# Zero multiplications ahead of the first chunk, a third pair of key buffers in the last stage, and another order of the last sums

### What does this kernel compute?

```python
kv = x @ W.T                                   # K and V, 1024 columns each
scores = einsum('bqd,bkd->bqk', x, K) + causal_mask
x = layernorm(x + (x + softmax(scores) @ V))
x_prev = x shifted by one token
xr, xk = mu_r*x + (1-mu_r)*x_prev, mu_k*x + (1-mu_k)*x_prev
r = sigmoid(xr @ W_r)
k_act = square(relu(xk @ W_k))                 # "keys": written to ka, read back
y = layernorm(x + r * (k_act @ W_v))
```

### Which lines change?

Three things change. (1) VectorE, not GpSimd, writes the zeros buffer, as its first instruction; TensorE multiplies those zeros ten times into a bank that the next product overwrites, then starts the first chunk with its four high-by-high matmuls as soon as ScalarE has cast the two high halves, and adds the low halves after. (2) From unit 38 on, three pair buffers are used in turn instead of two; the third lies where a weight slot of the stage before was, so its first load waits for the last product of that stage (pe_m[3] at 16), and later loads wait for the unit three before. (3) After the last step VectorE makes the late sum of row group 14 before the early sum of group 15.

```diff
--- before.py
+++ after.py
@@ -106,7 +106,7 @@
           for b, offs in enumerate([[oD + 24 * KB, oC + 8 * KB, oC + 15 * KB, oC + 22 * KB],
                                     [oE, oE + 7 * KB, oB + 8 * KB, oB + 15 * KB]])]
 
-    TP = [at(f"TP{i}", [128, 1024], F32, o) for i, o in enumerate([oD + 4 * KB, oB, oB + 4 * KB])]
+    TP = [at(f"TP{i}", [128, 1024], F32, o) for i, o in enumerate([oD + 4 * KB, oB, oB + 4 * KB, oD + 16 * KB])]
     SU = [at(f"SU{i}", [128, 1024], F32, o) for i, o in enumerate([oX, oD])]
     SN = [at(f"SN{i}", [128, 512], F32, o) for i, o in enumerate([oE + 14 * KB, oC + 29 * KB, oD + 4 * KB])]
     OUT = [at(f"OUT{i}", [128, 512], F32, o) for i, o in enumerate([oD + 6 * KB, oB + 22 * KB, oST + 4 * STG_B])]
@@ -154,7 +154,7 @@
     st_w = {o: sem(f"st_w{o // KB}") for o in sorted(set(UNIT_AT))}
     ld_w = [sem(f"ld_w{i}") for i in range(3)]
     ld_wg = sem("ld_wg")
-    ld_t = [sem(f"ld_t{i}") for i in range(2)]
+    ld_t = [sem(f"ld_t{i}") for i in range(3)]
 
     ld_pt = [sem(f"ld_pt{i}") for i in range(3)]
     st_o = [sem(f"st_o{i}") for i in range(3)]
@@ -172,7 +172,7 @@
     v_c = {k: sem(f"v_c{k}") for k in (11, 22, 21, 12)}
     v_u = {k: sem(f"v_u{k}") for k in (2, 3, 4)}
     v_last = sem("v_last")
-    v_rm, v_y, v_init = sem("v_rm"), sem("v_y"), sem("v_init")
+    v_rm, v_y, v_init, v_zero = sem("v_rm"), sem("v_y"), sem("v_init"), sem("v_zero")
 
 
     a_st, a_p, a_pt, a_exp, a_xt = sem("a_st"), sem("a_p"), sem("a_pt"), sem("a_exp"), sem("a_xt")
@@ -181,7 +181,7 @@
     a_sm, a_nm, a_sq = sem("a_sm"), sem("a_nm"), sem("a_sq")
 
     g_rs, g_nb, g_s, g_add = sem("g_rs"), sem("g_nb"), sem("g_s"), sem("g_add")
-    g_step, g_zero = sem("g_step"), sem("g_zero")
+    g_step = sem("g_step")
 
 
 
@@ -380,15 +380,27 @@
 
         return 8 * (g // 4) + (3, 4, 7, 8)[g % 4]
 
+    def tp_at(x):
+
+        return 0 if x < 4 else 1 + x % 2 if x < 38 else (3, 1, 2)[(x - 38) % 3]
+
     def tp(x):
-        return TP[0] if x < 4 else TP[1 + x % 2]
+        return TP[tp_at(x)]
+
+    def keys_landed(wait, x):
+
+        wait(ld_t[tp_at(x) - 1], 32 * [tp_at(i) for i in range(32, x + 1)].count(tp_at(x)))
 
     def su(x):
         return SU[0] if x < 4 else SU[x % 2]
 
     def pair_free(wait, x):
 
-        if x >= 6:
+        if x >= 39:
+            wait(v_ac, 2 * (x - 2))
+        elif x == 38:
+            wait(pe_m[3], 16)
+        elif x >= 6:
             wait(v_ac, 2 * (x - 1))
         elif x >= 4:
             wait(pe_s, 40)
@@ -439,7 +451,7 @@
             t0 = (3 - b) * 512
             for e, c in enumerate((p + 4, p)):
                 sy.dma_start(out=tp(x)[:, e * 512:(e + 1) * 512],
-                             in_=ka_d[c * 128:(c + 1) * 128, t0:t0 + 512]).then_inc(ld_t[x % 2], 16)
+                             in_=ka_d[c * 128:(c + 1) * 128, t0:t0 + 512]).then_inc(ld_t[tp_at(x) - 1], 16)
 
         def store_out(o):
 
@@ -554,7 +566,7 @@
 
                 def refill(y):
 
-                    x = y + 4 if y + 4 < 32 else y + 2
+                    x = y + 4 if y + 4 < 32 else y + 2 if y < 36 else y + 3
                     if 32 <= x < 48 or y + 4 < 32:
                         if x == 8:
                             for i in range(2):
@@ -593,6 +605,8 @@
                     refill(y + 1)
                     store(4 * u + 3)
                 else:
+                    if t == 0:
+                        load_unit(38)
                     refill(y)
                     if t > 0:
                         store_rows(2 * t - 2)
@@ -642,7 +656,7 @@
             if x < 32:
                 gp.wait_ge(v_mx, 2 * x + 2)
             else:
-                gp.wait_ge(ld_t[x % 2], 32 * ((x - 32) // 2 + 1))
+                keys_landed(gp.wait_ge, x)
             if x < 5:
                 if x > 0:
                     gp.wait_ge(v_ac, 2 * x)
@@ -672,8 +686,7 @@
             gp.tensor_tensor(X1[g % NROW][:, c], X1[g % NROW][:, c], RR[g % NROW][:, c], op=ALU.add).then_inc(g_add, 1)
 
         gp.wait_ge(pe_p, 8)
-        gp.memset(ZERO, 0.0).then_inc(g_zero, 1)
-        gp.wait_ge(g_zero, 1)
+        gp.wait_ge(v_zero, 1)
         for i in range(2):
             dst = x1t_d[i * 512:(i + 1) * 512, 0:128].rearrange("(c p) s -> p c s", p=128)
             gp.dma_start(out=dst, in_=ZERO.rearrange("p (c s) -> p c s", s=128)).then_inc(st_zero, 16)
@@ -729,9 +742,24 @@
         def staged(n):
             te.wait_ge(v_st, plain(n))
 
+
+        warm = ZERO.bitcast(BF16)
+        te.wait_ge(v_zero, 1)
+        for _ in range(10):
+            te.matmul(PS[7], warm[:, 0:128], warm[:, 0:512], start=True, stop=True)
+        te.wait_ge(a_st, 2)
+        for j in range(4):
+            te.matmul(PS[j], WK[0][:, 0, j * 128:(j + 1) * 128], XP[0][0][:, 0, :], start=True, stop=False)
+        staged(1)
+        for j in range(4):
+            c = slice(j * 128, (j + 1) * 128)
+            te.matmul(PS[j], WK[0][:, 0, c], XP[0][1][:, 0, :], start=False, stop=False)
+            te.matmul(PS[j], WK[1][:, 0, c], XP[0][0][:, 0, :], start=False, stop=False)
         for cc in range(NCH):
             staged(3 * cc + 1)
             for j in range(8):
+                if cc == 0 and j < 4:
+                    continue
                 if j == 4:
                     staged(3 * cc + 2)
                 c = slice(j * 128, (j + 1) * 128)
@@ -960,6 +988,7 @@
             weight_1(u)
             weight_2(u)
 
+        ve.memset(ZERO, 0.0).then_inc(v_zero, 1)
         ve.memset(NEGH, -0.5)
         ve.memset(CONST0.ap(), 0.0).then_inc(v_init, 1)
         low_st(0, 34)
@@ -1209,9 +1238,9 @@
                     quarter(b, k + 3)
         x1 = X1[15 % NROW]
         ve.wait_ge(v_u[4], 24)
-        early(15, 1, SN[1])
         ve.wait_ge(pe_m[4], 24)
         late(14, 0, bank(23, 4)).then_inc(v_last, 1)
+        early(15, 1, SN[1])
         ve.wait_ge(pe_m[3], 24)
         step(late(15, 1, bank(23, 3)))
         step(ve.bn_stats(BN[:, 6:12], x1[:, 512:1024]))
@@ -1349,7 +1378,7 @@
             if x < 32:
                 sc.wait_ge(v_mx, 2 * x + 2)
             else:
-                sc.wait_ge(ld_t[x % 2], 32 * ((x - 32) // 2 + 1))
+                keys_landed(sc.wait_ge, x)
             sc.copy(flat(AC[b % 2][p][0], 0, 3), tp(x)[:, 0:768]).then_inc(a_ac, 1)
 
         def high_sums(x):
```

### What does the profiler show before the change?

One profiled execution on the slowest core, in us unless ns is written; L12 is line 12 of the kernel. 1 busy time (PEld: TensorE's weight loads), 2 busy tenths in 40 slices (PEclk: granted clock), 3 DMA queues, 4 the chain that ended last, 5 costly groups with the idle time before them and its releaser, 6 DMA issues.

```text
span 1167.4 us, 18333 instructions; the slowest of 8 cores (1157.3 to 1167.4 us)
## 1 busy us (share of the span) xinstructions
PE 1140.9 (98%) x6128; PEld 598.7 (51%) x6128; DVE 610.6 (52%) x906; ACT 448.2 (38%) x737; POOL 275.4 (24%) x355
## 2 busy tenths in 40 slices
PE   7999999999999999999999999999999999999996
PEld 3444444444444445454454557888874444444442
DVE  4635455642332233354432457876657665476864
ACT  4534233331221022223221334666564453245664
POOL 0000000000000011111111234533333333288872
PEclk9999999999999999999999999999999999999998
DMA  7635266652232142465947765766445553567661
GB/s 195 197 109 198 77 195 198 198 172 100 99 109 28 36 89 79 105 169 127 236 115 145 194 190 184 221 208 199 137 141 188 179 176 128 169 213 240 211 236 72
DMA packets 141932, 182.77 MB, mean 157 GB/s; under 512 B 44048, under 2 KB 95504, under 8 KB 141840
## 3 DMA queue, kind: packets, MB, share of 16 engines
q1 hardware_dynamic: 134512, 155.92, 45.4%
q0 software_dynamic: 7328, 25.69, 7.7%
HBM read 108.18 MB, written 64.49 MB: 148 GB/s over the span
## 4 chain that ended last, share of the span: by engine, by line
PE 84%; DMA 6%; POOL 3%; issue 2%; ACT 1%; DVE 1%; SPq 1%; POOLq 0%; DVEq 0%; ACTq 0%
PE ps L725 23%; PE ps L726 23%; PE ps L727 23%; DMA TP<-ka 3%; DMA PT<-PH 3%; PE ps L876 2%; PE ps L881 2%; PE ps L880 2%; PE ps L878 2%; PE ps L879 2%; PE ps L877 2%; PE ps L799 1%; POOL X L672 1%; POOL SU L657 1%; POOL SU L658 1%
## 5 line engine op out<-in xcount | busy, mean ns | idle before, releaser
L657 POOL TENSOR_TENSOR SU<-TP 128x256 f32<-128x256 f32 x48 | 39.6, 824 | 187.3 <-DVE TP L1056 134.9
L1117 DVE TENSOR_TENSOR OUT<-SN,ps 128x512 f32<-128x512 f32 x94 | 64.0, 681 | 35.4 <-PE ps L727 34.3
L625 POOL DMA_DIRECT2D Z<-xtok x16 | 8.9, 554 | 288.6 <-PE ps L727 287.7
L1117 DVE TENSOR_TENSOR SN<-SN,ps 128x512 f32<-128x512 f32 x72 | 49.2, 683 | 37.8 <-PE ps L727 36.8
L695 POOL DMA_DIRECT2D x1t<-XTS x32 | 24.4, 765 | 182.7 <-ACT XTS L1324 182.4
L1308 ACT ACTIVATE PROB<-ps,NEGM 128x512 f32<-128x512 f32 (+3 forms) x36 | 22.5, 630 | 99.7 <-DVE NEGM L1008 99.7
L1324 ACT COPY XTS<-ps 128x512 f32<-128x512 f32 x32 | 18.4, 584 | 88.3 <-PE ps L799 88.2
L905 DVE SCALAR_TENSOR_TENSOR PH<-PH,PROB 128x512 bf16<-128x512 bf16 (+3 forms) x36 | 21.8, 623 | 56.8 <-ACT PH L1318 56.7
L1432 ACT ACTIVATE OUT<-OUT 128x512 f32<-128x512 f32 x32 | 20.1, 627 | 64.7 <-DVE OUT L1117 64.7
L660 POOL TENSOR_TENSOR SU<-TP,SU 128x256 f32<-128x256 f32 x48 | 42.1, 876 | 8.0 <-POOL SU L659 1.3
L672 POOL TENSOR_TENSOR X<-X,RR 128x512 f32<-128x512 f32 x30 | 41.2, 1386 | 11.1 <-DVE RR L1159 11.0
(11 more groups left out here) (441 smaller groups left out, 3486.7 us busy)
## 6 DMA issues: line engine op xcount, KB each, us to landing
STG<-x1t SPq DMA_DIRECT2D x64, 256.5 KB, 4.6
STG<-x SPq DMA_DIRECT2D x56, 256.0 KB, 4.7
WA<-wc SPq DMA_DIRECT2D x28, 512.0 KB, 5.2
Z<-xtok POOLq DMA_DIRECT2D x16, 512.0 KB, 5.5
x<-Z POOLq DMA_DIRECT2D x16, 512.0 KB, 4.0
x1t<-XTS POOLq DMA_DIRECT2D x32, 256.0 KB, 3.0
ka<-OUT SPq DMA_DIRECT2D x32, 256.0 KB, 3.3
r<-OUT SPq DMA_DIRECT2D x32, 256.0 KB, 2.8
```

Source lines behind the costliest of these rows:

```text
L657: step(gp.tensor_tensor(s1, a21, a22, op=ALU.add))
L1117: ve.tensor_tensor(out, a, ps, op=ALU.add).then_inc(count, 1)
```

### How fast was the old version?

| what | value |
|---|---|
| time, median of 3 runs | 1165.01 us (1164.82 to 1165.49) |
| profiled execution: its own time | 1168.97 us |
| profiled execution: span of its slowest core (core 2) | 1167.4 us |
| spans of the 8 cores | 1157.3 to 1167.4 us |
| mean granted TensorE clock, by core | 0.995 to 0.997 |
| PE busy | 1140.9 us, 98% of the span, 6128 matmuls |
| VectorE (DVE), ScalarE (ACT), GpSimd (POOL) busy | 610.6, 448.2, 275.4 us |
| chain that ended last, share by engine | PE 84%, DMA 6%, POOL 3%, issue 2%, ACT 1%, DVE 1% |

### Did it help?

The kernel needs nearly the same time, 0.40% less.

Over 22 runs the changed kernel took 0.9960 of the time of the kernel before, 95% interval 0.9949 to 0.9972. On 1165.01 us that is 4.7 us less (3.3 to 5.9), about 1160.3 us. The profiled execution took 1166.28 us, the span of its slowest core (core 4) 1164.7 us, of the others 1153.7 to 1161.4 us.

A forecast was written before the change was run, and what follows sets the result against it. TensorE was taken to bound the start and through the last stage, a chain of small VectorE, ScalarE and GpSimd operations the last 12 us. Savings of 3.1 + 1.2 + 1.3 = 5.6 us gave 1159.4 us, between 1156.5 and 1162.3 us.

The forecast's parts named there:

- the start: First matmuls: ten zero matmuls and high halves first save about 3.1 us, from fewer slow steps and an earlier start.
- the third pair: Last stage: loads run one unit ahead, removing TensorE's 1.8 us wait for a split unit; 1.2 us of it counted.
- the end: After the last matmul: group 14's late sum goes sooner, only VectorE's own chain remains, about 1.3 us saved.
- zeros that bring up the clock: Start: zeros use up most of the half-speed stretch; some three of 14 slow steps remain, 11 x 0.21 = 2.3 us go.
- an earlier first product: Start: the high half of the weights is cast at 6.14 us, 0.9 us before the low half at 7.08 us.
- chunks land faster than TensorE eats them: Start: chunk loads keep ahead of TensorE, so the gain of about 3.1 us should hold.
- one landing of the first chunk, 6.1 us: Start: high half cast at 6.14 us; zeros should fill about 1.7 to 6.0 us, before data arrive.
- The way to a slower kernel that the prediction named: Third pair's first load holds the queue, GpSimd falls behind, TensorE waits some 9 us more in last stage: 1168 us; slower 0.03.
- the last normalisation waited for a root on GpSimd queued behind that of group 14: Tail: the normalisation at 1162.16 us waited for that root; without this, about 1.3 us are saved.

### Why was the prediction right in its total and wrong in its parts?

The prediction was 1159.4 us, a gain of 5.6 us; measured was a ratio of 0.9960 (0.9949 to 0.9972), 4.7 us, about 1160.3 us. The gain has one main source: VectorE's late sum of row group 14 (it uses a product of the last step) was put ahead of the early sum of group 15 (its products are there before), and the tail behind the last matmul fell from 12.05 to 9.92 us, by 2.1 us on every core. With that order alone undone the tail was 12.10 us again. The start brought 1.3 us and the third pair of buffers 0.7 us, as means of the eight cores; together 4.1 us. The 0.6 us from there to the measured 4.7 us lie inside its interval and were not traced further.

That the total came so near is in part luck: the start was put 1.8 us and the third pair 0.5 us too high, the end 0.8 us too low.

**The start was put at 3.1 us and gave 1.3 us.** (The two terms of that sum, 2.3 us by zeros that bring up the clock and 0.9 us by an earlier first product, make 3.2 us.) The mechanism was right as far as the products of K: they ended 2.3 us sooner (49.54 against 51.88 us in the mean), 0.8 us of it by the earlier first product and 1.5 us by pace. The step that failed is that chunks land faster than TensorE eats them, so that the gain would hold. It holds for the chunks that the products of K need (on core 5 those took 41.6 us from first to last, about as long as the products of V without a wait, 41.4 us). But the products of V need the banks, the accumulators in which K stands, and ScalarE and VectorE read those banks only after the 34th chunk, in program order; VectorE was done with that chunk at 45.7 to 49.9 us before and 47.6 to 49.7 us after. It came no sooner for the faster start: in the program the load of a chunk waits for VectorE, not for TensorE. Before, TensorE came later than that on every core and saw nothing, as on core 0 of the kernel before, where VectorE began with the first bank at 49.25 us and TensorE with V at 50.64 us, without a wait:

```profile
49.25 3.07 DVE L905 SCALAR_TENSOR_TENSOR K0L<-K0H,ps 128x512 bf16<-128x512 bf16 x5
...
50.64 0.38 PE L725 MATMUL ps<-WVH,XP0H 128*128 128x512 bf16 x1
```

After, on four of the eight cores TensorE came first. It waited up to 2.5 us, and on the core with that wait the granted clock then fell to its lower level for 3.4 us, which cost 1.7 us more. With the banks read after chunk 30 the wait was gone on all cores, and the second 512 tokens began 1.4 us sooner still (90.51 against 91.87 us). The zeros show it most sharply. Leaving them out of the changed kernel put the start of the second 512 tokens back by 0.2 us, less than the 0.7 us by which kernels with equal starts differ there; leaving them out where the banks are read early put it back by 1.9 us. So the zeros, priced at 2.3 us, gave next to nothing in the change as made: almost all that they earned was spent in the wait where TensorE passes from the banks of K to V. What the start did bring came mostly from the high halves put first: without zeros the second 512 tokens still began 1.1 us sooner than before.

**Ten zeros did not suit every core.** The prediction took one landing of the first chunk, 6.1 us, from one core. In the changed kernel the first real product began between 5.98 and 8.35 us. On cores 1, 3 and 5, where it was latest, the zeros had ended 1.9 to 2.4 us before it. On core 1 the clock rose at 5.6 us, fell back at 9.0 us and rose for good at 12.4 us; on core 3 it first rose at 14.3 us, and K ended at 52.84 us there, no sooner than before (52.28 us). On core 5, with a gap of 1.9 us, it stayed up from 6.7 us on. The length of the gap does not decide alone: after gaps of 1.97 us it stayed up on a core of the kernel with the banks read early and fell on a core of the one with two pairs. With 18 zeros, which run on until the chunk is there or nearly, it stayed up on all eight cores. The Trainium skill, in "TensorE: Matmul & The Clock Gate", section "What's actually happening", says that the throttled state is the default and that activity releases it; the traces agree, since on core 0 of the kernel with 18 zeros products of zeros alone brought the granted clock to 1.00 at 5.1 us, and its first real product began at 7.34 us.

**The third pair was put at 1.2 us and gave 0.7 us.** The mechanism was right: the last stage took 144.82 to 147.56 us before, 144.82 to 144.98 us after, and with two pairs again up to 147.31 us, TensorE waiting for the same kind of unit. The size was read from the core that waited most but one; five of the eight cores had hardly any such wait to lose. On the slowest core it can count in full, and with two pairs the kernel took 0.9981 of the time before, 2.4 us over the changed kernel, though the intervals overlap. The way to a slower kernel that the prediction named, GpSimd falling behind because the first load of the third pair waits for the stage before, did not happen: with the change no core lost more than 0.2 us in that stage. The third pair does not rule the wait out: in four of the five other kernels that have it two to four cores still lost 0.3 to 0.8 us there, but none the 1.1 to 2.7 us that two pairs cost on two to four cores.

**The order of the last sums was put at 1.3 us and gave 2.1 us.** The step was right that the last normalisation waited for a root on GpSimd queued behind that of group 14: from VectorE's variance to the start of that root 1.64 us passed before (1159.86 to 1161.50 us) and 0.30 us after (1158.86 to 1159.16 us), which is the 1.3 us. Left out of the sum were two things. VectorE's own chain to the variance became 0.5 us shorter: its first product of two buffers took 1.19 us before, beside a GpSimd addition, and 0.69 us in its new place behind that addition. And the last two stores stood in their queue behind the store of group 14: from the start of the last normalisation to their issue 1.22 us passed before (1162.16 to 1163.38 us) and 0.90 us after (1159.82 to 1160.72 us), 0.3 us less. 1.3, 0.5 and 0.3 us make the 2.1 us. The rows of before on which this rests, core 2 (its last matmul begins at 1155.32 us):

```profile
1152.92 1.27 POOL L672 TENSOR_TENSOR X<-X,RR 128x512 f32<-128x512 f32 x1 [4.49 <-DVE RR L1159]
...
1153.54 1.19 DVE L1167 TENSOR_TENSOR OUT<-RR,SN 128x512 f32<-128x512 f32 x1 [0.17 <-DVE SN L1117]
...
1155.32 0.38 PE L727 MATMUL ps<-WA,AC13L 128*128 128x512 bf16 x1
...
1159.86 0.15 DVE L1220 TENSOR_SCALAR VE<-MV 128x1 f32<-128x1 f32 x1 [0.18 <-DVE MV L1218]
...
1161.50 0.55 POOL L635 TENSOR_TENSOR RS<-VE,NEGH 128x1 f32<-128x1 f32 x1
...
1163.38 1.22 SPq L482 DMA_DIRECT2D y<-X  x2
```

Which core ends last in an execution is decided by none of this. The attention part takes 323 to 333 us, depending on how long TensorE waits there for transposed probabilities; core 4, the slowest in the profiled execution after, waited 7.2 us there and twice got the lower clock for 3.4 us. That this spread makes the interval of the ratio as wide as it is, is likely but was not shown.

### What carries over to other kernels?

When an engine is made to start sooner, look for the next place where it meets something that does not start sooner, such as a buffer that another engine frees in program order behind transfers; before the change that wait is hidden, and no wait in the old profile names it, but the time at which the other engine gets there can be read. A gain on the chain behind the last matmul reached every core here, in every trace that has the new order; one that fills waits counts only on the cores that wait, so read such rows on all cores before pricing them. When several operations stand ready in the tail of a kernel, put first the one that feeds the longest chain on other engines.

### What did the runs show of the hardware that was not expected?

A wait much shorter than the start-up idleness can cost the clock: after waits of 2.2 to 2.5 us between the last product of K and the first of V (one core each in the changed kernel, the one with the old order of sums and the one with two pairs) the granted clock was at its lower level for 3.4 us, and the products of V that followed took 43.1 us instead of 41.4 us. After waits of 0.7 to 1.6 us there it did not fall.

With the order of sums of before, a VectorE product of two buffers took 1.19 us when it began beside a GpSimd addition, and 0.69 us in its new place behind that addition; the product of a buffer and a bank, begun at the same point beside the same addition, took 0.69 us, on all eight cores. The Trainium skill, in "SBUF — State Buffer", section "SBUF: two separate sides", says that a VectorE operation with two inputs in the buffer memory and a GpSimd operation that reads it take a shared pair of ports by turns, for a whole instruction; the traces fit that: the product of two buffers ended 0.55 us after the addition did. That is less than its own 0.69 us, so its first 0.14 us or so passed beside the addition, or the end that the profile gives for the addition is off by as much.
